# Attention over keys with an MLP score: splitting unnormalised probabilities on GpSimd, broadcasting them through 64x64 tiles, and two loads of the mask

**Profile.** How to read it: one execution, slowest core, us unless ns; L and a number is a source line. 1 busy time by engine, 2 the same in 40 slices (tenths; PEclk the granted TensorE clock), 3 DMA queues, 4 the chain that set the end, 5 groups by cost and what they waited for, 6 DMA issues and landing times.

```text
span 153.3 us, 5030 instructions; the slowest of 8 cores (151.2 to 153.3 us)
## 1 busy us (share of the span) xinstructions
PE 120.0 (78%) x1291; PEld 58.9 (38%) x1291; DVE 129.7 (85%) x692; ACT 95.4 (62%) x261; POOL 54.0 (35%) x102
## 2 busy tenths in 40 slices
PE   5477760999569898989989898989898989876350
PEld 1043520544225354444435353535353535322110
DVE  1799972968998989898988889898989898988893
ACT  0238632557619494949494949494949585854794
POOL 7699999996970000000000000000000000003593
PEclk9968999569999999999999999999999999999555
DMA  4899999999999584838493949494920000000000
GB/s 90 173 286 316 209 110 300 367 305 324 335 331 319 215 254 180 261 169 257 177 287 148 267 167 277 172 293 155 317 97 0 4 4 0 4 0 2 4 0 17
DMA packets 3722, 27.57 MB, mean 180 GB/s; under 512 B 576, under 2 KB 832, under 8 KB 1984
## 3 DMA queue, kind: packets, MB, share of 16 engines
q1 hardware_dynamic: 3552, 27.22, 58.1%
q10 hardware_dynamic: 144, 0.04, 0.1%
HBM read 27.13 MB, written 0.13 MB: 178 GB/s over the span
## 4 chain that ended last, share of the span: by engine, by line
DVE 28%; issue 21%; PE 21%; DMA 13%; ACT 4%; SPq 4%; DVEq 3%; POOL 2%; ACTq 1%; POOLq 0%
DVE junk L549 13%; DMA ring<-keys 13%; PE ps L400 10%; PE ps_b L434 7%; DVE rest L529 3%; DVE middle L533 3%; DVE nmax L519 3%; PE ps_b L449 3%; DVE high L525 3%; ACT pr L326 2%; POOL h L288 2%; SPq L225 2%; DVEq L548 2%; DVE we L483 2%; SPq L229 2%
## 5 line engine op out<-in xcount | busy, mean ns | idle before, releaser
L549 DVE SCALAR_TENSOR_TENSOR junk<-ring,ps_b 128x200 f32<-128x200 f32 x238 | 73.0, 357 | 4.6 <-PE ps_b L449 4.4
L310 ACT ACTIVATE h<-ps,bias 128x200 f32<-128x200 f32 x128 | 46.3, 431 | 31.3 <-PE ps L400 30.7
L400 PE MATMUL ps<-ring,we 128*64 128x200 f32 x512 | 57.3, 358 | 9.3 <-DMA ring<-keys 7.4
L400 PEld LDWEIGHTS ps<-ring,we 128*64 128x64 f32 x512 | 34.8, 143 | 27.2 <-issue 23.0
L272 POOL TENSOR_SCALAR we<-par,w_key 128x168 f32<-128x168 f32 x64 | 36.1, 666 | 0.0
L320 ACT ACTIVATE h<-ps,par 128x400 f32<-128x400 f32 x64 | 34.4, 591 | 1.7 <-PE ps L412 1.4
L264 POOL COPY sc<-neg 128x200 f32<-128x200 f32 x16 | 5.7, 359 | 82.2 <-ACT pr L326 82.1
L412 PE MATMUL ps<-h,par 64*64 64x400 f32 x256 | 30.8, 532 | 0.2 <-ACT h L320 0.2
L449 PE MATMUL ps_b<-parts,sel 32*128 32x200 bf16 x246 | 22.9, 255 | 5.9 <-DVE junk L549 4.1
L434 PE MATMUL ps_b<-h,w_sb 128*32 128x200 f32 x240 | 13.3, 337 | 9.3 <-DVE junk L549 9.3
L449 PEld LDWEIGHTS ps_b<-parts,sel 32*128 32x128 bf16 x246 | 7.5, 93 | 32.9 <-issue 32.9
(11 more groups left out here) (34 smaller groups left out, 48.8 us busy)
## 6 DMA issues: line engine op xcount, KB each, us to landing
ring<-keys SPq DMA_DIRECT2D x13, 1600.0 KB, 9.0
ring<-keys SPq DMA_DIRECT2D x4, 800.0 KB, 16.8
ring<-keys SPq DMA_DIRECT2D x4, 400.0 KB, 7.8
mask_sb<-mask SPq DMA_DIRECT2D x4, 150.0 KB
par<-params SPq DMA_DIRECT2D x1, 256.0 KB, 3.8
out<-out_t SPq DMA_DIRECT2D x2, 64.0 KB, 4.7
par<-params ACTq DMA_DIRECT2D x1, 37.0 KB, 4.0
```

The costliest lines, as they stand in the source:

```text
L310: ins = nc.scalar.activation(h1[:, t % 2, j, u * S:(u + 1) * S], ps_1[k % 2][:, u * S:(u + 1) * S], ACT.Relu, bias=bias1[:, 2 * k + u:2 * ...
L400: mm = pe.matmul(ps_1[k % 2][half * H:(half + 1) * H, u * S:(u + 1) * S], we[:, r, :], ring[:, n % RING, i * S:(i + 1) * S], start=True, s ...
L549: nc.vector.scalar_tensor_tensor(out=junk[:, m % JUNK, :], in0=ring[:, n % RING, i * S:(i + 1) * S], scalar=1.0, in1=bank[:, j * S:(j + 1) ...
```

**Old kernel.**

| | before |
|---|---|
| time, median of 3 executions | 154.8 us (154.78 to 155.02) |
| profiled execution, its own time | 154.84 us |
| span of its slowest core (of all eight) | 153.3 us (151.2 to 153.3) |
| busy: TensorE, VectorE, ScalarE, GpSimd | 120.0, 129.7, 95.4, 54.0 us |
| `copy_predicated` on the first scores | begins at 25.03 us, after 3.15 us idle for the mask |
| VectorE building `we`: 32 rows with the constant in PSUM, 56 with it in SBUF | mean 268 ns, 339 ns |
| summing one row (VectorE, line 549), mean; distance of the starts in a run of them | 357 ns; 0.28 us |
| GpSimd: one hidden unit of `we` (168 columns); a product of 128x200; a fill of 128x200 | mean 666, 633, 359 ns |
| TensorE granted clock, 40 to 140 us; 140 to 154 us | 1.00; 0.58 |

**Computes.**

```python
q = jnp.broadcast_to(query[:, None, :], keys.shape)           # query 2048x128, keys 2048x200x128
att_input = jnp.concatenate([q, keys, q - keys, q * keys], axis=-1)
h1 = relu(einsum('bsk,kh->bsh', att_input, W1) + b1)          # 512 -> 64
h2 = relu(einsum('bsh,hg->bsg', h1, W2) + b2)                 # 64 -> 64
scores = (einsum('bsg,go->bso', h2, W3) + b3)[..., 0]
scores = jnp.where(mask == 0, -1e9, scores)
weights = softmax(scores, axis=-1)
output = einsum('bs,bsd->bd', weights, keys)
```

**Change tried.**

- **Split.** `pr` has a 201st column that holds 1/sum. The four operations that split into parts move from VectorE to GpSimd, work on 128x201 and no longer multiply by 1/sum; VectorE keeps the reciprocal, which it writes into that column. The column is split and broadcast like the rest, and the summing instruction takes it as its `scalar`, from PSUM, in place of 1.0.
- **Broadcast.** A row is spread by two matmuls, 64 partitions in and 64 out, each with 201 columns, so a burst has 8 matmuls in place of 4. `QUAD_ORDER` makes the two pairs of a burst lie in different halves of the partitions. `sel` is cleared on GpSimd and then filled by four small copies there.
- **Weights.** VectorE builds 112 rows (80 before the steps begin, all with the constant in PSUM; 32 after steps 3 and 4), GpSimd the other 144, in four slices with the splits of chunks 0 to 3 behind them.
- **Mask.** Chunks 0 to 2 are loaded where the whole mask was, the other 13 ahead of the keys of chunk 6.
- **Order and end.** Both halves of layer 1 are issued ahead of layer 3, and 2 pairs of rows in place of 7 are left to GpSimd and ScalarE.

```diff
@@ constants
+SC = S + 1
-MASK_AFTER = 5
+MASK_AFTER, MASK_FIRST = 5, 3
+QUAD_ORDER = (0, 2, 1, 3)
-WE_ROWS = 88
-WE_EARLY, WE_START = 32, 60
-FILL_AFTER = (38, 50)
+WE_ROWS = 112
+WE_START = 80
+W3_AFTER = 10
+SLICES = (34, 45, 56, 64)
-SOFTMAX_OPS = [[[0], [1], []], [[2], [3], [4]], [[5, 6], [], []]]
+SOFTMAX_OPS = [[[0], [1], []], [[2], [], []], [[], [], []]]
-    units = [(n, u, q) for n in range(NCH) for u in range(2) for q in range(QUADS)]
+    units = [(n, u, q) for n in range(NCH) for u in range(2) for q in QUAD_ORDER]
-HELPED = [110, 112, 114, 116, 118, 121, 123]
+HELPED = [120, 122]
@@ buffers
-        sel = sb("sel", [P, R4, P], BF16)
+        sel = sb("sel", [P, 2, R4, H], BF16)
-        pr = sb("pr", [P, 2, S])
+        pr = sb("pr", [P, 2, SC])
...
-        help_prob = [h1[:, x, 0, :] for x in range(2)]
+        help_prob = [sb(f"help_prob{x}", [P, 2 * SC])[:, :] for x in range(2)]
@@ sync: the loads
+            def load_mask(part, n0, n1):
+                for q in range(QUADS):
+                    sp.dma_start(mask_sb[32 * q:32 * q + R4 * PARTS, n0:n1, :],
+                                 mask[q * R4 * PARTS:(q + 1) * R4 * PARTS, n0:n1, :]).then_inc(mask_loaded[part], 16)
...
                 if i == MASK_AFTER:
                     sp.wait_ge(mask_cleared, 1)
-                    for q in range(QUADS):
-                        sp.dma_start(mask_sb[32 * q:32 * q + R4 * PARTS, :, :],
-                                     mask[q * R4 * PARTS:(q + 1) * R4 * PARTS]).then_inc(mask_loaded, 16)
+                    load_mask(0, 0, MASK_FIRST)
             for n in range(PIECES[-1][0] + 1, NCH):
+                if n == RING - 1:
+                    load_mask(1, MASK_FIRST, NCH)
@@ gpsimd
+            nc.gpsimd.memset(sel[:, :, :, :], 0.0).then_inc(sel_cleared, 1)
...
-            nc.gpsimd.tensor_copy(sel[:, :, :], par[:, SEL_AT:SEL_AT + R4].unsqueeze(2).to_broadcast([P, R4, P])
-                                  ).then_inc(sel_ready, 1)
+            for q in range(QUADS):
+                if q:
+                    pool.wait_ge(sel_ready, q)
+                rows = slice(32 * q, 32 * (q + 1))
+                nc.gpsimd.tensor_copy(sel[rows, q % 2, :, :],
+                                      par[rows, SEL_AT:SEL_AT + R4].unsqueeze(2).to_broadcast([32, R4, H])
+                                      ).then_inc(sel_ready, 1)
...
+            def weights(h0, h1):
+                for h in range(h0, h1):
+                    ins = nc.gpsimd.tensor_scalar(we[:, WE_ROWS:, h], q_t[:, WE_ROWS:], w4[:, h:h + 1], w_key[:, h:h + 1],
+                                                  ALU.mult, ALU.add)
+                if h1 == H:
+                    ins.then_inc(we_slice, 1)
+
+            def split_parts(n):
+                b = n % 2
+                pool.wait_ge(rinv_ready, n + 1)
+                if n >= 1:
+                    pool.wait_ge(parts_ready, n)
+                nc.gpsimd.tensor_scalar(high[:, :], pr[:, b, :], par[:, NOT0_AT:NOT0_AT + 1], 1.0,
+                                        ALU.mult, ALU.mult).then_inc(split, 1)
+                pool.wait_ge(split, 3 * n + 1)
+                nc.gpsimd.tensor_tensor(rest[:, :], pr[:, b, :], high[:, :], ALU.add).then_inc(split, 1)
+                pool.wait_ge(split, 3 * n + 2)
+                nc.gpsimd.tensor_scalar(middle[:, :], rest[:, :], par[:, IS2_AT:IS2_AT + 1], 1.0,
+                                        ALU.mult, ALU.mult).then_inc(split, 1)
+                pool.wait_ge(split, 3 * n + 3)
+                if n >= 2:
+                    pool.wait_ge(bc_done, 2 * QUADS * (n - 1))
+                nc.gpsimd.tensor_tensor(parts[:, b, :], rest[:, :], middle[:, :], ALU.add).then_inc(parts_ready, 1)
...
+            for n in range(NCH):
+                upto = SLICES[n] if n < len(SLICES) else H
+                if done < upto:
+                    weights(done, upto)
+                done = upto
+                split_parts(n)
+                if n + 2 < NCH:
+                    fill(n + 2)
+            for k in HELPED:
+                products(k)
@@ tensor: broadcast(units) and the order
                 for j in range(2):
                     for k in units:
                         n, u, q = UNITS[k]
-                        mm = pe.matmul(ps_b[BANK["unit", k][0]][:, j * S:(j + 1) * S],
-                                       sel[32 * q:32 * (q + 1), 2 * u + j, :], parts[32 * q:32 * (q + 1), n % 2, :],
-                                       start=True, stop=True)
+                        pair = slice(64 * (q // 2), 64 * (q // 2 + 1))
+                        for half in range(2):
+                            mm = pe.matmul(ps_b[BANK["unit", k][0]][half * H:(half + 1) * H, j * SC:(j + 1) * SC],
+                                           sel[pair, q % 2, 2 * u + j, :], parts[pair, n % 2, :],
+                                           start=True, stop=True)
...
                 if t < NSTEP:
                     layer1(t, 0)
+                    layer1(t, 1)
                 for n in range(NCH):
                     if t == l3_step(n):
                         layer3(n)
-                if t < NSTEP:
-                    layer1(t, 1)
@@ vector: weights, softmax, sum_rows
-                                                         in1=w_key_ps if 4 * k < WE_EARLY else w_key[:, :],
+                                                         in1=w_key_ps,
...
-            later = {3: [(weights, 15), (weights, 16)], 4: [(weights, 17), (weights, 18)],
-                     5: [(weights, 19)], 6: [(weights, 20), (weights, 21)]}
+            later = {3: [(weights, k) for k in range(20, 24)], 4: [(weights, k) for k in range(24, 28)]}
...
-                elif op == 2:
-                    nc.vector.reciprocal(rinv[:, b:b + 1], rsum[:, b:b + 1]).then_inc(split, 1)
-                elif op == 3: ... elif op == 4: ... elif op == 5: ... else: ...
+                else:
                     dve.wait_ge(exp_done, n + 1)
+                    nc.vector.reciprocal(pr[:, b, S:SC], rsum[:, b:b + 1]).then_inc(rinv_ready, 1)
...
                     nc.vector.scalar_tensor_tensor(
                         out=junk[:, m % JUNK, :], in0=ring[:, n % RING, i * S:(i + 1) * S],
-                        scalar=1.0, in1=bank[:, j * S:(j + 1) * S], op0=ALU.mult, op1=ALU.mult,
+                        scalar=bank[:, j * SC + S:(j + 1) * SC], in1=bank[:, j * SC:j * SC + S], op0=ALU.mult, op1=ALU.mult,
```

More of the change, by code:

```diff
@@ L160, in build_program @@
         sc = sb("sc", [P, 2, S])
-        pr = sb("pr", [P, 2, S])
+        pr = sb("pr", [P, 2, SC])
         nmax = sb("nmax", [P, 2])
         rsum = sb("rsum", [P, 2])
[L164 to L168, removed]
-        help_prob = [h1[:, x, 0, :] for x in range(2)]
+        high = sb("high", [P, SC], BF16)
+        rest = sb("rest", [P, SC])
+        middle = sb("middle", [P, SC], BF16)
+        parts = sb("parts", [P, 2, SC], BF16)
+        help_prob = [sb(f"help_prob{x}", [P, 2 * SC])[:, :] for x in range(2)]
         help_prod = [h1[:, x, 1, :] for x in range(2)]
@@ L184, in build_program @@
         params_loaded = sem("params_loaded")
-        mask_loaded = sem("mask_loaded")
+        mask_loaded = [sem("first_mask_loaded"), sem("rest_mask_loaded")]
         first_keys = [sem(f"first_keys{i}") for i in range(len(PIECES))]
@@ L195, in build_program @@
         w3_ready = sem("w3_ready")
+        sel_cleared = sem("sel_cleared")
         sel_ready = sem("sel_ready")
@@ L208, in build_program @@
         exp_done = sem("exp_done")
+        rinv_ready = sem("rinv_ready")
         split = sem("split")
@@ L247, in _ @@
             nc.gpsimd.memset(w3_sb[:, :, :], 0.0).then_inc(cleared, 1)
+            nc.gpsimd.memset(sel[:, :, :, :], 0.0).then_inc(sel_cleared, 1)
             nc.gpsimd.memset(mask_sb[:, :, :], 0).then_inc(mask_cleared, 1)
             pool.wait_ge(params_loaded, 16)
-            nc.gpsimd.tensor_copy(sel[:, :, :], par[:, SEL_AT:SEL_AT + R4].unsqueeze(2).to_broadcast([P, R4, P])
-                                  ).then_inc(sel_ready, 1)
+            pool.wait_ge(sel_cleared, 1)
+            pool.wait_ge(mask_cleared, 1)
+            pool.wait_ge(cleared, 1)
+            for q in range(QUADS):
[5 more added lines that the diff above has]
+                                      ).then_inc(sel_ready, 1)
+            pool.wait_ge(sel_ready, QUADS)
             nc.gpsimd.tensor_scalar(neg[:, :], par[:, B3_AT:B3_AT + 1], -1.0, NEG_INF, ALU.mult, ALU.add).then_inc(neg_ready, 1)
@@ L264, in fill, with products @@
                 nc.gpsimd.tensor_copy(sc[:, n % 2, :], neg[:, 0:1].to_broadcast([P, S])).then_inc(filled, 1)
[L266 to L280, removed]
+            def weights(h0, h1):
[20 more added lines that the diff above has]
+                nc.gpsimd.tensor_tensor(parts[:, b, :], rest[:, :], middle[:, :], ALU.add).then_inc(parts_ready, 1)
+            def products(k):
+                x, n = HELPED.index(k), UNITS[k][0]
```

(34 more changed lines are left out.)

**Forecast.** The prediction took VectorE as the pace before and TensorE after, at about 6.9 us a chunk; it summed 6.6 (steady) + 1 (first chunks) + 2 (chunk 2) - 0.6 (end) = 9 us saved, giving 145.5 us, range 140.5 to 151.0.

**After the run.** The kernel now needs 7.3% less time.

The changed kernel is faster: ratio 0.927 to the kernel before, 95% interval 0.9216 to 0.9325. It took 143.7 and 144.0 us against 154.8 us before. The profiled execution took 144.0 us.

The account below looks back on a forecast made before the run.

Parts of the forecast that it names:

- Direction and size: Whole kernel: 145.5 us, range 140.5 to 151.0; faster 0.92, same 0.02, slower 0.06.
- The forecast's terms: Whole kernel: 6.6 us saved in 11 steady chunks, 1 in the first chunks, 2 at chunk 2, 0.6 given back.
- The four operations taken off VectorE make the chunk shorter: Steady chunks: VectorE paces them; four split operations fewer, about 1.5 us a chunk, save 0.6 us in each of 11.
- TensorE then sets the pace at 6.9 us: Steady chunks after the change: TensorE, busy 6.74 us a chunk before, becomes the limit at about 6.9 us.
- Eight 64x64 matmuls in 0.25 to 0.4 us a burst: TensorE's bursts, four a chunk: eight matmuls run four abreast, 0.25 to 0.4 us against 0.35 us for four before.
- The feared 0.7 us a burst: TensorE's bursts: if 64x64 matmuls don't overlap, 1.4 us a chunk more, about 8.3 us a chunk and 163 us.
- VectorE needs 5.5 to 6 us: VectorE's work a chunk once the four split operations, about 1.5 us, have left it: some 5.5 to 6 us.
- Chunk 2 comes 2 us earlier, 1 us more in the first chunks: Start: 3/16 of the mask brings chunk 2 some 2 us earlier; GpSimd's splits in the first four chunks save 1 us.
- as forecast (2.5): GpSimd's splits: about 2.5 us by its 633 ns product, fitting beside TensorE's about 6.9 us a chunk.
- The end gives back 0.5 to 1 us: End: GpSimd split 1 us longer and ten more rows on VectorE lose 0.5 to 1 us, partly hidden; 0.6 booked.

**Why the prediction was right, and which of its steps was wrong.**

In this part a chunk's length is the distance from its layer 3 to the next one's in the steady stretch (chunks 3 to 14), and the usual chunk is the length that most of them have.

**Direction and size: right, the size in part by luck.** It said 145.5 us with 140.5 to 151.0 us; the changed kernel took 143.7 and 144.0 us. Two causes of nearly the same size carry the outcome. Issuing the second half of layer 1 ahead of layer 3 did it in the steady stretch: alone in the kernel before it gave a ratio of 0.9655, about 5 us, and taking it out of the changed kernel cost 6.7 us (150.6 against 143.9 us). Moving the split to GpSimd is worth 5.5 us on top (149.4 against 143.9 us with it put back), of which 4.2 us fall ahead of layer 3 of chunk 3. Loading the mask in two parts adds 2 us or less. These shares overlap and aren't to be summed. How the building of the weights is divided between VectorE and GpSimd, and the 2 pairs of rows in place of 7 that are helped at the end, weren't changed alone, so their own shares stay open. The forecast's terms came out as 6.4 us for 6.6 in the steady stretch, 5.9 us for 3 at the start and 0.7 us given back for 0.6 at the end: the first fits by luck, since a cause that wasn't in the sum gave much of it. Two slips in the sum were small: 9 us off 154.8 us make 145.8 us, and its 7.48 us a chunk is the length of the usual chunk, where the chain of waits that it read gave 7.70 us as a mean over thirteen.

**The four operations taken off VectorE make the chunk shorter: the wrong step.** The prediction saw TensorE and VectorE both about 90% busy, called VectorE the pace, and booked the whole steady gain of 0.6 us a chunk on the split. The order of the layers wasn't in its sum at all. The order alone took the usual chunk from 7.48 to 7.05 us; the split alone, with the old order, leaves it at 7.40 us; only both give 6.83 us. With the order changed alone, VectorE's timeline of a chunk is its own operations one after another, with 0.19 us of waiting for the exponential. The 0.43 us more before the change were VectorE waiting, once a chunk, for a burst that stood in TensorE's queue behind layer 3 and the second half of layer 1: from the start of `copy_predicated` to the next row sum it took 0.69 us, and 0.28 us with the order changed. The sign was on the page before: layer 3 (line 434) carried 9.3 us of idle time until VectorE's row sums freed a bank, and VectorE's row sums (line 549) 4.4 us until a burst came. The split was also worth less than the 1.5 us that it took off VectorE, since the row sums grew by 16 x 0.065 = 1.0 us a chunk.

**TensorE then sets the pace at 6.9 us: right number, wrong reason.** The chain of waits after the change names TensorE alone, and its busy share between 60 and 80 us is 20.00 of 20 us. Yet with 1.0 for the scalar of VectorE's row sums, the usual chunk fell from 6.83 to 6.60 us with TensorE's work unchanged. The wait hides inside a merged row. ScalarE's and TensorE's timelines of the kernel after:

```profile
68.10 0.46 ACT L380 ACTIVATE pr<-sc,nmax 128x200 f32<-128x200 f32 x1 [1.59 <-DVE nmax L576]
...
68.56 1.06 ACT L371 ACTIVATE h<-ps,par 128x400 f32<-128x400 f32 x2
```

```profile
66.54 0.84 PE L466 MATMUL ps<-h,par 64*64 64x400 f32 x8
...
69.28 1.37 PE L466 MATMUL ps<-h,par 64*64 64x400 f32 x8
70.55 0.37 PE L508 MATMUL ps_b<-parts,sel 64*64 64x201 bf16 x8
```

The same eight records of layer 2 take 0.84 us in one step and 1.37 us in the next; in the chain 0.67 and 1.29 us, so 0.62 us is waiting. They write banks that a ReLU of layer 2 has to empty first, and that ReLU stands in ScalarE's queue behind the exponential, which waited 1.59 us for VectorE's maximum, which stands behind two row sums. That way the price of a row sum reaches TensorE: with the cheaper row sums the burst behind these records starts 0.98 us after them in place of 1.27 us, which is the size of the 0.23 us that the chunk lost. Taking this wait away by issuing the exponential behind the ReLUs didn't help: the reciprocal and a burst then waited in its place, and the kernel took 149.2 and 149.8 us. The Trainium skill, Trainium Kernel Development and Optimization, Performance Expectations, says that matmul busy time is a bad metric for how near a kernel is to its roofline, because matmuls are pipelined. The trace agrees, with 20.00 of 20 us busy beside a chunk that could still lose 0.23 us without a matmul less.

**Eight 64x64 matmuls in 0.25 to 0.4 us a burst: right, and worth nothing.** They take 0.37 us, the four of 32x128 took 0.34 to 0.35 us; with one 32x128 matmul a row put back in the changed kernel the usual chunk was 6.84 us and the time 142.0 to 142.4 us. The feared 0.7 us a burst didn't come.

**VectorE needs 5.5 to 6 us: too low.** The prediction took the row sum as it was. With the scalar from PSUM rows start 0.35 us apart in place of 0.285, so 16 rows take 5.6 us, and with 0.9 us for the three softmax operations that stay VectorE needs about 6.5 us. In the usual chunk that costs 0.23 us; in the tail, where VectorE sums row after row, 1.7 us (20.9 against 19.2 us from layer 3 of chunk 14 to the end).

**Chunk 2 comes 2 us earlier, 1 us more in the first chunks: right kind, half the size.** Together 3 us were booked and 5.9 us came. Chunk 2's layer 1 starts at 21.04 us on the slowest core, where it was 27.02 us, but VectorE's weights then end only at 30.7 us and hold back chunk 0's row sums. With the mask loaded whole again layer 3 of chunk 3 was 2.0 us later; with the split back on VectorE it was 4.2 us later, for the split of chunk 0 stood between blocks of weight rows. GpSimd did the split in parallel, in 2.56 us a chunk as forecast (2.5).

**The end gives back 0.5 to 1 us: right**, 0.7 us.

**What to carry to other kernels.**

When two engines both show about 90%, look for the wait that each has once a period, and ask what stands behind it in that engine's queue. Work with no part in the wait can often go ahead of it for one moved call; here that was worth about as much (5 us) as moving a fifth of VectorE's work away (5.5 us). A chain that names only TensorE, without any idle time, isn't proof that TensorE is the limit: compare equal groups of matmuls with one another, and make another engine's operation cheaper as a test.

**What the runs showed of the hardware.**

- A VectorE row sum (128x200, 32-bit, one operand in PSUM) with its pointer scalar in PSUM too: mean 424 ns and 0.35 us from start to start, against 357 ns and 0.285 us with the constant 1.0. No run had the column in SBUF, so how much of it is the pointer and how much PSUM stays open.
- The same 128x64 multiply-add on VectorE is cheaper with its second tensor in PSUM than in SBUF: 40 in 7.76 us (0.194 us each) after, 28 in 8.09 us (0.289 us each) before, GpSimd building weights beside it both times. So the 112 rows after take 21.7 us of VectorE, the 88 rows before 21.3 us (6.2 + 15.1).
- GpSimd's 128x201 product takes 572 ns and its multiplication by a column 443 ns, so its four split operations cost 2.56 us from first start to last end where VectorE's took 1.5 us.
- Cores of the same execution differ by 1.0 to 7.2 us at layer 3 of chunk 3 and much less in the usual chunk behind it: in the changed kernel with the old order, six cores had layer 3 of chunk 3 at 42.3 to 43.3 us, the other two at 46.3 and 49.3 us, and all of them a usual chunk of 7.40 us from there on. A single late start can hide or fake a gain of 2 us in the time of the slowest core.
